# Scores and maxima in halves of the array's rows, and one reduction for two neighbouring banks, in a three-layer transformer kernel

## The chip, the cores and the metric

The kernel runs on all 8 cores of one Trainium2 chip. The cores do not talk to each other: each has one quarter of the tokens of one of two sequences as its own and computes what it needs of the others' itself. The time is that of the slowest core in device microseconds, the median over runs. Each core has TensorE (PE, matrix products into the eight banks of PSUM), VectorE (DVE), ScalarE (ACT), GpSimd (POOL) and SyncE (SP, here the queue that issues transfers).

## The reference

A rotation of x by the exponential of a skew matrix, then three transformer layers on `x` of shape (2, 1024, 288): each is adaptive layer norm, attention with 16 heads of 18 elements, projection, and a feed-forward part (a mixture of 4 experts in the first layer). What the change touches is the attention:

```python
scores = jnp.einsum('blhd,bmhd->bhlm', q * scale, k)
attn = jax.nn.softmax(scores, axis=-1)
o = jnp.einsum('bhlm,bmhd->blhd', attn, v).reshape(b, l, c)
```

The second layer also normalises q and k per head.

## The kernel before

**Layout.** Heads go in four units (quads) of four heads. In a projected tile a head has a strip of 32 partitions, 18 of them used. q and k are split in a high and a low fp32r part (`qh`, `ql`, `kh`, `kl`). A unit has 1,024 queries in two halves (parts; layers 0 and 1 have 8 parts), in layer 2 only the core's own 256 queries (4 parts).

**Maxima.** The softmax subtracts a maximum. For each part, head, tile of 128 queries and half of the keys, one matmul (L1155, layer 2: L1149) writes 128 x 512 scores to one bank, and DVE reduces them to a column of `mx` (L1029). In layers 0 and 1 the matmul takes `qz`, a tile that is zero but for the strip of one head, over all 128 rows. 32 such maxima make a part (16 in layer 2). DVE then combines the halves of keys (`top`, L1042), PE turns the result (task "turn", L1158), DVE negates it into `mh` (L1033), and SP sends it as row 54 into `qr`.

**Scores.** `qr` and `kr` hold, per head, three stacked blocks of 18 rows (high, low, high against high, high, low) and the row of the maximum. In `qr` each of the four heads has its own columns and the rows of the other head of its pair are zero (memset, L861); the matmul (L1180) runs over all 128 rows of `kr`, where two heads lie at rows 0 and 64.

**A step** is one tile of 128 keys of one part. PE's order in it (at the end of `attention`) is: scores of heads 0 and 1 for the next step, a third of the step's tasks, scores of heads 2 and 3, a third of the tasks, the weighing `weigh` of this step (L1194: exponentials times values, four heads in four column quarters of the array), the last third. ACT takes the exponentials of two heads at a time (L894); the scores have four banks (`psS`), one set, so the scores of the next step wait for them. The weighing adds up in `psO`.

**Order.** `Plan` lays out the tasks by hand: in the opening projections, values and the maxima of part 0 in a ring of seven banks; in the steps the maxima of the next part, some four a step (two in layer 2), with the projections of the next unit, in a ring of `RING` = 3 banks (`psM`). A task takes the next bank of the ring, and PE waits until the task that had it before is served (`after`). DVE serves in the same order and counts up `dve_served`. In layers 0 and 1, of 64 steps 53 have maxima (about four each) and the last 11 none.

**Transfers.** SP issues in order: `alone(g)` copies the strips of part g's queries into `qz`, head by head, each behind the last maximum of that head of part g-1; `rows(n)` stacks a unit; `maxima(g)` sends the maxima.

## Time and profile before

| | |
|---|---|
| median of 3 runs | 1536.56 us (1535.56 to 1605.24) |
| profiled execution, span of the slowest core | 1538.1 us |
| PE, DVE, ACT, POOL busy | 84%, 58%, 43%, 19% |
| attention, maxima: reductions (L1029) on DVE | 332.6 us in 520 |
| attention, maxima: matmuls (L1155) | 180.2 us in 469 |
| attention, scores (L1180) | 191.7 us in 640 |
| attention, weighing (L1194) | 159.8 us in 1280 |
| exponentials (L894) on ACT | 285.6 us in 320 |

An engine's busy time is the union of its instructions; matmuls overlap, so the mean of one times their count is more than their busy time. A busy share of the span is a mean over stages: the rotation (to 230 us), attention and feed-forward part of three layers. PEld is PE's loading of weights, which goes on beside its matmuls.

### The profile page before, as it was taken

The page shows a single profiled execution, that of the slowest core. Times are in us where ns is not written, and L with a number is a line of the kernel's source. Part 1 is how long each engine was busy: PE and PEld are TensorE (multiplying, and loading weights), DVE is VectorE, ACT ScalarE, POOL GpSimd, SP SyncE. Part 2 cuts the span into 40 slices and gives each one's busy share as a digit, 9 for nine tenths or more (in the row PEclk, how much of TensorE's full clock was granted, in tenths as well). Part 3 has the DMA queues.
Part 4 walks back from the last instruction along what each step waited for, and adds up shares of the span by engine and source line. Part 5 has one row for each costly group of instructions (what it writes and reads, how often), then busy time and mean ns, then how long its engine had stood idle before and what let it go on. Part 6 is the DMA issues. An engine that isn't in the chain of part 4 may idle for free. (4 is left out here: it accounts for less than half of the span.)

```text
span 1538.1 us, 20284 instructions; the slowest of 8 cores (1516.7 to 1538.1 us)
## 1 busy us (share of the span) xinstructions
PE 1293.9 (84%) x7383; PEld 874.4 (57%) x7383; DVE 892.4 (58%) x2026; ACT 666.6 (43%) x1066; POOL 290.2 (19%) x246
## 2 busy tenths in 40 slices
PE   4778867899999977879899868999999956959895
PEld 1333436555555457778799755655555445956454
DVE  4777858576767253664633566565657345372624
ACT  2333315255556623222233343456565633344463
POOL 1001007000020022450500141101010021047313
PEclk9999968899999977877779888899999977989897
DMA  7212100111202033202000002020202031003120
GB/s 197 71 43 64 36 1 13 43 37 39 53 5 51 1 101 143 81 0 82 1 0 1 1 0 55 4 53 4 52 4 52 1 108 62 1 1 73 45 87 30
DMA packets 21434, 65.26 MB, mean 42 GB/s; under 512 B 6890, under 2 KB 10946, under 8 KB 19416
## 3 DMA queue, kind: packets, MB, share of 16 engines
q1 hardware_dynamic: 19032, 60.43, 13.8%
q0 software_dynamic: 2304, 3.54, 1.0%
q8 instruction: 59, 0.97, 0.3%
q14 instruction: 39, 0.32, 0.1%
HBM read 42.54 MB, written 0.33 MB: 28 GB/s over the span
## 5 line engine op out<-in xcount | busy, mean ns | idle before, releaser
L1029 DVE TENSOR_REDUCE a_stats<-a_psM 128x1 f32<-128x512 f32 x520 | 332.6, 684 | 131.2 <-PE a_psM L1155 114.4
L894 ACT ACTIVATE a_shared<-a_psS 128x1024 f32<-128x1024 f32 (+1 forms) x320 | 285.6, 937 | 209.6 <-PE a_psS L1180 208.9
L1180 PE MATMUL a_psS<-a_qr,a_kr 128*128 128x512 f32 (+1 forms) x640 | 191.7, 391 | 4.7 <-DMA a_qr<-a_mh 3.6
L1669 DVE TENSOR_TENSOR g_gl<-g_g,g_gh 128x512 fp32r<-128x512 f32 (+1 forms) x99 | 79.6, 805 | 197.8 <-ACT g_g L1637 197.6
L1155 PE MATMUL a_psM<-a_kh,a_qz 128*128 128x512 f32 x469 | 180.2, 429 | 8.2 <-ACT a_t L955 4.2
L1194 PE MATMUL a_psO<-a_shared,a_v 128*32 128x512 f32 (+1 forms) x1280 | 159.8, 572 | 1.0 <-ACT a_shared L894 1.0
L1155 PEld LDWEIGHTS a_psM<-a_kh,a_qz 128*128 128x128 f32 x469 | 82.7, 190 | 114.4 <-DVE a_stats L1029 85.5
L1180 PEld LDWEIGHTS a_psS<-a_qr,a_kr 128*128 128x128 f32 x640 | 115.2, 194 | 47.6 <-ACT a_shared L894 19.4
L1636 ACT ACTIVATE g_gh<-g_psU,f_b1e 128x512 fp32r<-128x512 f32 (+1 forms) x63 | 41.5, 659 | 127.8 <-PE g_psU L1698 127.7
L1713 PE MATMUL g_psA<-f_W2H,g_gh 128*128 128x288 f32 x234 | 73.1, 313 | 14.6 <-DVE g_gl L1669 7.7
L449 PE MATMUL r_psR<-r_A,r_sel 128*128 128x288 f32 (+42 forms) x128 | 43.9, 425 | 46.3 <-DVE r_A L355 39.0
L278 ACT ACTIVATE r_scr<-r_psR 64x288 f32<-64x288 f32 (+31 forms) x64 | 24.4, 382 | 119.4 <-PE r_psR L449 119.4
L1713 PE MATMUL g_psA<-f_W2L,g_gh 128*128 128x288 f32 x234 | 72.5, 310 | 0.0
L1713 PE MATMUL g_psA<-f_W2H,g_gl 128*128 128x288 f32 x234 | 72.5, 310 | 0.0
L458 PE MATMUL r_psZ<-r_wc,r_silu 96*1 96x387 f32 x144 | 57.8, 491 | 7.3 <-DMA r_bc<-in_b_cond 7.3
L1636 ACT ACTIVATE g_gh<-g_psU,g_b1e 128x512 fp32r<-128x512 f32 x36 | 24.8, 689 | 89.6 <-PE g_psU L1698 89.6
L1451 PE MATMUL p_ps<-early_wp,room 128*128 128x288 f32 x144 | 48.3, 504 | 12.2 <-DVE early_wp L1369 8.8
L1713 PEld LDWEIGHTS g_psA<-f_W2H,g_gh 128*128 128x128 f32 x234 | 47.8, 204 | 18.7 <-DVE g_gl L1669 9.1
L1376 POOL TENSOR_TENSOR f_W1L<-f_raw,f_W1H 128x2304 fp32r<-128x2304 f32 x3 | 15.8, 5257 | 210.4 <-ACT f_W L1475 210.4
L1194 PEld LDWEIGHTS a_psO<-a_shared,a_v 128*32 128x32 f32 x1280 | 25.6, 109 | 51.3 <-issue 39.1
L1698 PE MATMUL g_psU<-f_XH,f_W1H 128*128 128x512 f32 (+1 forms) x126 | 42.6, 424 | 13.8 <-ACTq L1626 13.8
L1713 PE MATMUL g_psA<-g_W2H,g_gh 128*128 128x288 f32 x144 | 45.0, 312 | 9.7 <-DVE g_gl L1669 9.7
(323 smaller groups left out, 2543.8 us busy)
## 6 DMA issues: line engine op xcount, KB each, us to landing
r_wc<-in_w_cond SPq DMA_DIRECT2D x8, 1306.1 KB
f_raw<-in_w SPq DMA_DIRECT2D x5, 1728.0 KB, 9.3
f_raw<-in_w SPq DMA_DIRECT2D x6, 1296.0 KB, 12.0
room<-in_wqkv SPq DMA_DIRECT2D x3, 2304.0 KB, 10.4
a_qr<-a_qh SPq DMA_DIRECT2D x64, 72.0 KB
a_kr<-a_kh SPq DMA_DIRECT2D x64, 72.0 KB
a_qz<-a_qh SPq DMA_DIRECT2D x64, 36.0 KB
a_qr<-a_ql SPq DMA_DIRECT2D x32, 72.0 KB
```

Source lines behind the costliest of these rows:

```text
L449: pe.matmul(psR[:, s:W], sel[:, :], A[:, s:W], start=True, stop=True).then_inc(row, 1)
L458: r = pe.matmul(psZ[0:NB, (p + c) % 2, 0:CC], silu[:, f, :], wc[:, p, f, c * CC:(c + 1) * CC], start=(f == 0), stop=(f == 2))
L894: act.activation(probs[kt % 2][:, 2 * pr:2 * pr + 2, :], psS[:, 2 * pr:2 * pr + 2, 0:QW], ACT.Exp, scale=SCALE).then_inc(ex, 1)
L1029: r = dve.tensor_reduce(mx[:, e // CPB, e % CPB:e % CPB + 1], ps, AX, ALU.max)
L1155: r = pe.matmul(ps, qz[:, h, t * P:(t + 1) * P], kh[unit % 2][:, keys], start=True, stop=True)
L1180: r = pe.matmul(psS[:, h, 0:QW], kr[n % STACKS][:, h // 2, kt * P:(kt + 1) * P], qr[n % STACKS][:, h, half * QW:(half + 1) * QW], start=Tr ...
L1194: r = pe.matmul(psO[HP * h:HP * (h + 1), 0:QW], v[:, kt, n * P + HP * h:n * P + HP * (h + 1)], probs[kt % 2][:, h, :], start=(kt == 0), st ...
L1451: r = pe.matmul(ps[:, n % 4, 0:C], o, wpg[:, q, :], start=(q == 0), stop=(q == QUADS - 1))
L1636: act.activation(gh[:, g % GS, :], psU[:, g % GS, 0:ch], func, bias=bias)
L1669: dve.tensor_tensor(gl[:, g % GS, :], g32[:, g % GS, :], gh[:, g % GS, :].bitcast(F32), ALU.subtract).then_inc(glow, 1)
L1698: r = pe.matmul(psU[:, g % GS, 0:ch], lhs, rhs, start=(a == 0), stop=(a == len(terms) - 1))
L1713: r = pe.matmul(psA[:, t, 0:C], lhs[:, h % GS, cols], rhs[e % 2][:, kt, :], start=(kt == 0 and a == 0), stop=(kt == KT - 1 and a == 2))
```

## The change

Four edits in one:

- The scores' matmul takes only 55 rows of `kr` and `qr` (heads 0 and 2 rows 0 to 54, heads 1 and 3 rows 64 to 118), in layer 2 the maxima 54 rows likewise. `qr` needs two heads' columns instead of four, and no zeros: its memsets go.
- In layers 0 and 1 the maxima take 64 rows: `qz` becomes two tiles (for odd and even parts) of two columns' sets, heads 0 and 1 in rows 0 to 63, heads 2 and 3 in rows 64 to 127.
- The maxima go in another order: the four heads of one tile of queries and half of keys follow each other, in turn in the lower and upper half of the array's rows. `mx` is laid out by that order, and the combination reads it with other strides.
- Where two successive tasks are maxima in neighbouring banks of one tensor (0 and 1, or 1 and 2 of `psM`), DVE reduces both in one instruction of 128 x 1,024 elements. It waits for the second bank, and counts `dve_served` up by 2 at its end.

The copies into `qz` wait for all maxima of part g-2 and count on one semaphore for all four heads, for which the first maximum of a part waits.

```diff
+        if kind == "max":
+            self.paired[n, e] = "alone"
+            if self.latest == (n, e - 1) and self.paired[self.latest] == "alone" and bank not in (0, RING) and self.banks[use - 1][0] == bank - 1:
+                self.paired[self.latest], self.paired[n, e] = "first", "second"
+        self.latest = (n, e) if kind == "max" else None
...
+    rows_of = lambda h, n: slice(64 * (h % 2), 64 * (h % 2) + n)
...
-        qz = None if few else sb("qz", [P, 4, QW], F32R)
-        qr = [sb(f"qr{i}", [P, 4, queries], F32R) for i in range(STACKS)]
+        qz = [] if few else [sb(f"qz{i}", [P, 2, QW], F32R) for i in range(2)]
+        qr = [sb(f"qr{i}", [P, 2, queries], F32R) for i in range(STACKS)]
...
+        def max_tile(e):
+
+            pair, h = divmod(e, 4)
+            return (h if few else (0, 2, 1, 3)[h]), pair // CPB, pair % CPB
...
-                if g == 0:
-                    sp.wait_ge(zeros_ok, 1)
+                if g < 2:
+                    sp.wait_ge(zeros_ok, g + 1)
+                else:
+                    after(sp, "max", g - 2, NMX - 1)
                 wait_high(sp, n, half)
                 for h in range(4):
-                    if g:
-                        after(sp, "max", g - 1, (h + 1) * CPB * TPW - 1)
                     head = slice(HP * h, HP * h + HD)
-                    sp.dma_start(f(qz[head, h, :]), f(qh[0][head, half * QW:(half + 1) * QW])).then_inc(z_in[h], 16)
+                    sp.dma_start(f(qz[g % 2][head, h % 2, :]), f(qh[0][head, half * QW:(half + 1) * QW])).then_inc(z_in[g % 2], 16)
...
-                    pool.memset(f(qr[i][:, :, :]), 0.0).then_inc(ones_ok, 1)
...
-                if kind in BY_ACT:
+                if kind in BY_ACT or kind == "max" and plan.paired[n, e] == "second":
                     return
+                both = kind == "max" and plan.paired[n, e] == "first"
                 if use is not None:
-                    dve.wait_ge(filled, use + 1)
+                    dve.wait_ge(filled, use + (2 if both else 1))
...
-                    r = dve.tensor_reduce(mx[:, e // CPB, e % CPB:e % CPB + 1], ps, AX, ALU.max)
+                    r = dve.tensor_reduce(mx[:, e:e + (2 if both else 1)], two_banks(use) if both else ps, AX, ALU.max)
...
-                r.then_inc(dve_served, 1)
+                r.then_inc(dve_served, 2 if both else 1)
...
-                        r = pe.matmul(ps, qr[unit][:, h, tokens], kr[unit][:, h // 2, keys], start=True, stop=True)
+                        rows = rows_of(h, MROW)
+                        r = pe.matmul(ps, qr[unit][rows, h // 2, tokens], kr[unit][rows, h // 2, keys], start=True, stop=True)
...
-                        if t == 0 and c == 0:
-                            pe.wait_ge(z_in[h], 16 * (n + 1))
-                        r = pe.matmul(ps, qz[:, h, t * P:(t + 1) * P], kh[unit % 2][:, keys], start=True, stop=True)
+                            pe.wait_ge(z_in[n % 2], 64 * (n // 2 + 1))
+                        rows = slice(64 * (h // 2), 64 * (h // 2 + 1))
+                        r = pe.matmul(ps, qz[n % 2][rows, h % 2, t * P:(t + 1) * P], kh[unit % 2][rows, keys], start=True, stop=True)
...
-                    r = pe.matmul(psS[:, h, 0:QW], kr[n % STACKS][:, h // 2, kt * P:(kt + 1) * P],
-                                  qr[n % STACKS][:, h, half * QW:(half + 1) * QW], start=True, stop=True)
+                    rows = rows_of(h, MROW + 1)
+                    r = pe.matmul(psS[:, h, 0:QW], kr[n % STACKS][rows, h // 2, kt * P:(kt + 1) * P],
+                                  qr[n % STACKS][rows, h // 2, half * QW:(half + 1) * QW], start=True, stop=True)
```

PE's instructions keep their order; what they wait for changes. DVE's change as follows. DVE before, in the steps of layer 0, the maxima of part 3: reductions of one bank (128x1 out), between them those for the sums and outputs of part 1, and at the end the combination.

```order
L1029 TENSOR_REDUCE a_stats<-a_psM 128x1 x19
L1035 RECIPROCAL a_inv<-a_psM 128x16
L1029 TENSOR_REDUCE a_stats<-a_psM 128x1 x4
L1038 TENSOR_TENSOR room<-a_u,a_psM 128x512
L1029 TENSOR_REDUCE a_stats<-a_psM 128x1 x9
L1042 TENSOR_TENSOR a_top<-a_stats 128x16
```

DVE with the change, the steps of layer 0, from the beginning of the maxima of part 3: reductions of two banks are those with 128x2 out.

```order
L1045 TENSOR_REDUCE a_stats<-a_psM 128x2
L1045 TENSOR_REDUCE a_stats<-a_psM 128x1
L1045 TENSOR_REDUCE a_stats<-a_psM 128x2
L1045 TENSOR_REDUCE a_stats<-a_psM 128x1
L1045 TENSOR_REDUCE a_stats<-a_psM 128x2
L1045 TENSOR_REDUCE a_stats<-a_psM 128x1 x3
L1045 TENSOR_REDUCE a_stats<-a_psM 128x2
L1045 TENSOR_REDUCE a_stats<-a_psM 128x1
```

Two-bank and one-bank reductions alternate, three banks at a time; where three lone ones follow each other, a projection has one of the banks between them. PE with the change, the step of layer 0 with the last three maxima of part 3 (with buffer numbers; the last two of them are one reduction): the scores (L1204), the maxima (L1178), the weighing (L1218).

```order
L1204 MATMUL a0_psS<-a0_qr1,a0_kr1 128x512 [waits r_c_got]
L1204 MATMUL a0_psS<-a0_qr1,a0_kr1 128x512
L1178 MATMUL a0_psM<-a0_kh1,a0_qz1 128x512 [waits r_dve_done]
L1204 MATMUL a0_psS<-a0_qr1,a0_kr1 128x512 [waits r_c_got]
L1204 MATMUL a0_psS<-a0_qr1,a0_kr1 128x512
L1178 MATMUL a0_psM<-a0_kh1,a0_qz1 128x512 [waits r_dve_done]
L1218 MATMUL a0_psO<-a0_shared,a0_v 32x512 [waits r_c_got]
L1218 MATMUL a0_psO<-a0_shared,a0_v 32x512 x3
L1178 MATMUL a0_psM<-a0_kh1,a0_qz1 128x512 [waits r_dve_done]
```

The names behind "waits" are those of semaphores' first users; `r_c_got` stands here for the exponentials (`ex`) and `r_dve_done` for `dve_served`. Nothing moved; each maximum stands where it stood, between or behind the same instructions, but the two that one reduction takes can lie on either side of scores (24 of layer 0's 69 pairs in steps), of a weighing (20), or next to each other (25). The opening of a layer has 14 pairs in layers 0 and 1.

## Rows read from the trace of the kernel before

**Rows 1.** The page's head and busy times.
```profile
span 1538.1 us, 20284 instructions; the slowest of 8 cores (1516.7 to 1538.1 us)
PE 1293.9 (84%) x7383; PEld 874.4 (57%) x7383; DVE 892.4 (58%) x2026; ACT 666.6 (43%) x1066; POOL 290.2 (19%) x246
```

**Rows 2.** Windows: stretch; PE, PEld, DVE, ACT, POOL busy us; clock, DMA share, GB/s.
```profile
400.00:500.00 100.00, 94.89 (x583) 53.23 (x585) 71.78 (x120) 59.57 (x66) 7.76 (x5) 1.00 0.15 38
```

**Rows 3.** Timeline of a step, layer 0: start, length, engine, line, idle before.
```profile
401.68 0.73 PE L1155 MATMUL a_psM<-a_kh,a_qz 128*128 128x512 f32 x2
402.22 2.48 DVE L1029 TENSOR_REDUCE a_stats<-a_psM 128x1 f32<-128x512 f32 x4 [0.56 <-PE a_psM L1155]
402.25 0.63 PE L1180 MATMUL a_psS<-a_qr,a_kr 128*128 128x512 f32 x2
402.92 1.94 ACT L894 ACTIVATE a_shared<-a_psS 128x1024 f32<-128x1024 f32 x2 [0.50 <-PE a_psS L1180]
...
403.41 0.39 PE L1155 MATMUL a_psM<-a_kh,a_qz 128*128 128x512 f32 x1
403.73 1.06 PE L1194 MATMUL a_psO<-a_shared,a_v 128*32 128x512 f32 x8
404.72 0.73 PE L1155 MATMUL a_psM<-a_kh,a_qz 128*128 128x512 f32 x2
```

**Rows 4.** Timeline, layer 0's opening: reductions back to back, a wait for a bank.
```profile
280.23 0.68 DVE L1029 TENSOR_REDUCE a_stats<-a_psS 128x1 f32<-128x512 f32 x1
280.83 0.68 DVE L1029 TENSOR_REDUCE a_stats<-a_psS 128x1 f32<-128x512 f32 x1
280.96 0.19 PEld L1155 LDWEIGHTS a_psS<-a_kh,a_qz 128*128 128x128 f32 x1 [0.36 <-DVE a_stats L1029]
280.96 0.50 PE L1155 MATMUL a_psS<-a_kh,a_qz 128*128 128x512 f32 x1
```

**Rows 5.** Timeline, layer 0: eight loads of weights for matmuls of 4 columns.
```profile
406.22 1.09 PEld L1162 LDWEIGHTS a_psM<-sumrow,a_u 128*128 128x128 f32 x8
```

**Rows 6.** Timeline of a step without maxima, layer 0.
```profile
520.34 1.07 PE L1194 MATMUL a_psO<-a_shared,a_v 128*32 128x512 f32 x8
521.34 1.40 PE L1180 MATMUL a_psS<-a_qr,a_kr 128*128 128x512 f32 x4
522.11 1.94 ACT L894 ACTIVATE a_shared<-a_psS 128x1024 f32<-128x1024 f32 x2 [0.16 <-PE a_psS L1180]
522.67 1.06 PE L1194 MATMUL a_psO<-a_shared,a_v 128*32 128x512 f32 x8
```

**Rows 7.** Groups by shape: busy us, mean ns of one, idle before.
```profile
L1194 PE MATMUL a_psO<-a_shared,a_v 128*32 128x512 f32 x1024 | 138.1, 611 | 0.8 <-ACT a_shared L894 0.8
L1651 DVE TENSOR_TENSOR g_tb<-g_psA,f_b 128x288 f32<-128x288 f32 x42 | 16.3, 447 | 6.8 <-PE g_psA L1713 6.8
L1038 DVE TENSOR_TENSOR room<-a_u,a_psM 128x512 f32<-128x512 f32 x16 | 11.0, 687 | 14.9 <-PE a_psM L1081 14.9
```

**Rows 8.** Timeline of PE, steps of layer 2.
```profile
1446.79 0.64 PE L1194 MATMUL a_psO<-a_shared,a_v 128*32 128x256 f32 x8
1447.36 0.50 PE L1149 MATMUL a_psM<-a_kr,a_qr 128*128 128x512 f32 x1
1448.49 0.64 PE L1194 MATMUL a_psO<-a_shared,a_v 128*32 128x256 f32 x8
```

**Rows 9.** Openings: a window of layer 0, copies on SP's queue, memsets of qr.
```profile
265.00:285.00 20.00, 16.22 (x61) 10.30 (x61) 19.64 (x34) 2.39 (x4) 4.90 (x2) 1.00 0.37 92
...
932.89 3.06 SPq L817 DMA_DIRECT2D a_qz<-a_qh  x4
...
L861 POOL MEMSET a_qr<- 128x4096 f32 x4 | 14.3, 3574 | 0.1
```

**Rows 10.** Windows: four-column matmuls in layer 1; steps without maxima.
```profile
1040.00:1050.00 10.00, 10.00 (x57) 8.05 (x57) 3.91 (x8) 4.23 (x5) 0.00 (x0) 0.84 0.01 2
530.00:540.00 10.00, 8.56 (x52) 3.09 (x50) 0.20 (x1) 6.68 (x8) 0.00 (x0) 1.00 0.00 1
```

More of the change, by code:

```diff
@@ L550, in __init__ @@
         self.numbers, self.index, self.bank_user, self.banks = [0, 0], {}, [], []
+        self.paired, self.latest = {}, None
         self.ring, self.last_in = RING + 4, {}
@@ L688, in attention @@
         bv = kr[1][rows_v, 1, 0:QUADS * P] if norm else sb("bv", [HP + 1, QUADS * P], F32R)[:, :]
-        mx = stats[:, :, :].rearrange("p t s -> p (t s)")[:, 0:4 * TPW * CPB].rearrange("p (t c) -> p t c", c=CPB)
+        mx = stats[:, :, :].rearrange("p t s -> p (t s)")[:, 0:4 * TPW * CPB]
         top = sb("top", [P, 4 * TPW])
@@ L712, in attention @@
         m_in = [sem(f"m_in{i}") for i in range(STACKS * HALVES)]
-        z_in = [sem(f"z_in{h}") for h in range(4)]
+        z_in = [sem(f"z_in{i}") for i in range(2)]
         block = ph.enter_context(nc.Block())
@@ L733, in bank, with two_banks @@
             return psM[:, b, :] if b < RING else psS[:, b - RING, :]
+        def two_banks(use):
+            b = plan.banks[use][0]
+            return psM[:, b:b + 2, :] if b < RING else psS[:, b - RING:b - RING + 2, :]
         def after(eng, kind, n, e):
@@ L761, in stack_free, with stack_rows @@
             else:
-                eng.wait_ge(ones_ok, 2 * (n + 1))
-        def stack_rows(eng, n, stacks, per_head, blocks, done):
+                eng.wait_ge(ones_ok, n + 1)
+        def stack_rows(eng, n, stacks, blocks, done):
             for h in range(4):
@@ L768, in stack_rows @@
                     at = 64 * (h % 2) + HD * a
-                    eng.dma_start(f(stacks[n % STACKS][at:at + HD, h // (2 // per_head), :]), f(src[HP * h:HP * h + HD, :])).then_inc(
+                    eng.dma_start(f(stacks[n % STACKS][at:at + HD, h // 2, :]), f(src[HP * h:HP * h + HD, :])).then_inc(
                         done[n % STACKS], 16)
@@ L773, in stack_queries @@
             hi, lo = qh[n % STAGE], ql[n % STAGE]
-            stack_rows(eng, n, qr, 2, (hi, lo, hi), qr_in)
+            stack_rows(eng, n, qr, (hi, lo, hi), qr_in)
         def stack_keys(eng, n):
             hi, lo = kh[n % 2], kl[n % STAGE]
-            stack_rows(eng, n, kr, 1, (hi, hi, lo), kr_in)
+            stack_rows(eng, n, kr, (hi, hi, lo), kr_in)
         def low_weights(eng, done, i, before=0):
@@ L803, in maxima @@
                     row = 64 * (h % 2) + MROW
-                    sp.dma_start(f(qr[n % STACKS][row:row + 1, h, half * QW:(half + 1) * QW]).rearrange("o (t c) -> o t c", c=P),
+                    sp.dma_start(f(qr[n % STACKS][row:row + 1, h // 2, half * QW:(half + 1) * QW]).rearrange("o (t c) -> o t c", c=P),
                                  f(mh[h * TPW:(h + 1) * TPW, :])).then_inc(m_in[g % (STACKS * HALVES)], 16)
@@ L854, in _ @@
         def _(pool):
-            if not few:
-                pool.memset(f(qz[:, :, :]), 0.0).then_inc(zeros_ok, 1)
+            for z in qz:
+                pool.memset(f(z[:, :, :]), 0.0).then_inc(zeros_ok, 1)
             low_weights(pool, w_lo, 0)
@@ L908, in stage_free @@
                     if not few:
-                        for h in range(4):
-                            act.wait_ge(z_in[h], 16 * ((n - 1) * HALVES + c + 1))
+                        act.wait_ge(z_in[c], 64 * n)
                     wait_stacked(act, n - STAGE)
@@ L1038, in serve @@
                     r = dve.tensor_tensor(oT[:, unit, half * QW:(half + 1) * QW], u[:, 0:QW], ps[:, 0:QW], ALU.mult)
-                r.then_inc(dve_served, 1)
-                if kind == "max" and e == NMX - 1:
-                    dve.wait_ge(dve_served, at + 1)
-                    dve.tensor_tensor(top[:, :], mx[:, :, 0], mx[:, :, 1], ALU.max).then_inc(comb, 1)
+                r.then_inc(dve_served, 2 if both else 1)
+                if kind == "max" and e + both == NMX - 1:
+                    dve.wait_ge(dve_served, at + 1 + both)
+                    if few:
+                        by_keys = mx.rearrange("p (t c h) -> p c h t", c=CPB, h=4)
+                        tops = top[:, :].rearrange("p (h t) -> p h t", h=4)
+                    else:
+                        by_keys = mx.rearrange("p (t c a b) -> p c b a t", c=CPB, a=2, b=2)
+                        tops = top[:, :].rearrange("p (b a t) -> p b a t", a=2, b=2)
+                    dve.tensor_tensor(tops, by_keys[:, 0], by_keys[:, 1], ALU.max).then_inc(comb, 1)
             if not norm:
@@ L1048, in bias_rows @@
                 if norm:
-                    dve.wait_ge(ones_ok, 4)
+                    dve.wait_ge(ones_ok, 2)
                 dve.memset(f(bv), 0.0).then_inc(one_ok, 1)
@@ L1143, in fill @@
                     unit, half = divmod(n, HALVES)
-                    h, t, c = e // (CPB * TPW), e // CPB % TPW, e % CPB
+                    h, t, c = max_tile(e)
                     tokens, keys = slice(half * QW + t * P, half * QW + (t + 1) * P), slice(c * CH, (c + 1) * CH)
```

## The prediction

> **What bounds the kernel now.** The page comes first. The profiled execution spans 1538.1 us on core 7, and TensorE (PE) is busy for 84% of it, VectorE (DVE) for 58%, ScalarE (ACT) for 43% [rows 1]. That average mixes stages, so next come the windows by stage: in 400 to 500 us, inside the attention of layer 0, PE is busy 94.89 us of 100 at full granted clock, DVE 71.78, ACT 59.57 [rows 2]. The change touches only the three attentions; what counts there is the loop of steps, 64 in layers 0 and 1 each and 32 in layer 2.
>
> The timeline of one step shows the order [rows 3]. Behind a weighing (L1194) come two maxima (401.68), the first pair of scores (402.25), a maximum, the second pair, a maximum (403.41), the next weighing (403.73), and at 404.72 the same place again: 3.04 us for a step. PE never stands still there. Its terms are: 0.99 us from a weighing to the first matmul behind it; about 0.235 us from one 512-column matmul to the next (two take 0.63 us, one 0.39); the first matmul after a weighing or a wait takes 0.11 more (0.50, [rows 4]) because its weights could not be loaded ahead; 0.32 us from the last matmul to the next weighing. 0.99 + 0.11 + 7 x 0.235 + 0.32 = 3.07, against 3.04 measured. In it DVE reduces four maxima in 2.48 us and then waits 0.56 us for PE; ACT waits 0.50 us before its two exponentials. So PE is the limit, but DVE stands close behind, and all are chained through PE's single queue.
>
> The latency terms of that chain [rows 4]: reductions that follow each other start 0.60 us apart (280.23, 280.83) and last 0.68 us; PE's matmul for that bank starts 0.05 us after the end (280.91 to 280.96); a matmul's end and DVE's start lie 0.04 us apart (401.68 + 0.50 to 402.22, [rows 3]).
>
> **What the change does, part by part.**
>
> *Row halves.* Nothing is removed from PE: 4 scores and the maxima remain, but neighbours now lie in different halves of the array. The trace holds no such pair. Bounds: 0.235 us each as now (no overlap), or down to almost nothing for the second. The nearest row for how fast instructions can follow is the eight loads of 128 weight columns with a 4-column matmul each, 1.09 us for 8, less 0.19 for one: some 0.12 to 0.13 us apart [rows 5]. That different parts of the array do work side by side is shown by the weighing, whose 8 matmuls in column quarters take 1.06 us in all [rows 3] at a mean of 0.61 us for one [rows 7]. I take 0.12 us for a neighbour in the other half and 0.235 us in the same half.
>
> How far would that alone bring a step? Three banks serve the maxima. After a weighing, maximum a (0.99 + 0.11 + 0.39 us), DVE starts (0.04), a's bank is free 0.73 us later (0.68 + 0.05), and the fourth maximum d, which needs that bank, stands before the next weighing (0.11 + 0.32): 0.99 + 0.11 + 0.39 + 0.04 + 0.73 + 0.11 + 0.32 = 2.69 us. So the step falls from 3.04 to 2.69: once PE is quicker, the path is this loop over DVE and a bank. In the 53 steps of a layer that have maxima this is -18.6 us. The 11 steps without maxima take 2.33 us now (520.34 to 522.67), of which ACT's two exponentials are 1.94 us [rows 6]; with scores done earlier they go to between 1.94 and 2.33, about -2 us. Together -20.5 us each in layers 0 and 1.
>
> *Pairs.* One reduction over 1,024 elements instead of two over 512. Its price is not in the trace; from below, no dearer fixed part than now (0.60 us apart, of which the second costs only its elements), from above 2 x 0.60 us. PSUM operands of 288 and 512 elements take 447 and 687 ns, so 1.07 ns an element [rows 7]; 0.68 + 512 x 1.07 ns = 1.23 us long, 1.15 us to the next start. A pair saves DVE 0.05 us. It costs something else: it starts when the *second* bank is filled and gives back *both* at its end, 1.23 + 0.05 = 1.28 us after its start. The banks are used 0, 1, 2, 0, 1, 2, so a pair (0,1) is followed by a lone 2 and again (0,1): the next pair cannot even begin to be filled before the last one ends, and what covers the refill is one single reduction of 0.60 us. What stands on PE between the two fills of a pair decides. The order rows show three placements, in layer 0's steps 20, 24 and 25 times; per start of a pair to the start of the next:
> - the weighing between them: 1.28 + 0.11 + 0.32 + 0.99 + 0.11 + 0.39 + 0.04 = 3.24 us;
> - a pair of scores between them: 1.28 + 0.11 + 0.47 (scores and the second fill at 0.12 or 0.235) + 0.39 + 0.04 = 2.29 us;
> - both right behind a weighing: the weighing begins 0.36 us into the pair before (0.47 for scores and the lone maximum, + 0.32, - 0.43 for that pair's own second fill and start), + 0.99 + 0.11 + 0.12 + 0.39 + 0.04 = 2.01 us.
>
> Four pairs and four lone maxima make three steps: 3.24 + 2 x 2.29 + 2.01 = 9.83 us, or 3.28 us a step against 3.04 us now. While DVE waits across a weighing, the instruction that waits on PE is the fill of bank 0, and behind it in the queue stand scores and weighing, so ACT waits too. DVE is then idle for 9.83 - 4 x 1.15 - 4 x 0.60 = 2.8 us of three steps, against 1.7 now.
>
> *The sum.* Layers 0 and 1: 53 x 0.24 = +12.7, -2 for the steps without maxima, and +2 for the 10 and 14 steps with a projection or spreading, of which a third or so wait for a bank that a pair holds 0.55 us longer (1.28 against 0.73): +12.7 each, +25. Layer 2: a step takes 1.70 us (1446.79 to 1448.49) with its weighing at 0.57 to the next matmul [rows 8]; the weighing between a pair's fills gives 1.28 + 0.11 + 0.32 + 0.57 + 0.54 = 2.82 us, the scores between them some 2.1, so three steps (two pairs) 4.9 us against 5.1: -0.07 x 19 = -1, taken as 0. Openings: layer 0's 32 first maxima are a DVE chain (19.64 us of 20 busy, [rows 9]) with seven banks; 14 pairs x 0.05 = -0.7 us, the same in layer 1. The first maximum now waits for all four copies of queries instead of one; in layer 1 these are issued in 3.06 us from 932.89 [rows 9], so about +1 us there. The dropped memsets of qr (3.57 us each on POOL, [rows 9]) lie beside the normalisation and projections: 0; if that cover were gone they would be a gain of at most 7 us. The second qz lets the copies for part g go out during part g-1, but no matmul waits for them now: 0. Sum: 1538.1 + 25 - 1.4 + 1 = 1563 us for the profiled execution; it stands 1.5 us above the median of 1536.56, so 1561 us.
>
> The Trainium skill speaks against the change too: "TensorEngine Tiling (Array Packing)", PSUM Bottleneck, says that tiling speeds up TensorE but not the evacuation of PSUM, which may become the bottleneck. The trace agrees as far as it can: four reductions are 2.40 us of a 3.04 us step. "TensorE: Matmul & The Clock Gate", Part 3, states that matmuls in different row groups start about 4 ns apart; by that the sum would be some 6 us lower (an estimate from that page), which no run here shows yet.
>
> **The rivals.**
> 1. *The halves gain and the pairs cost nothing.* Were the reductions cheaper in pairs than I think, or PE's reordering to hide the bank waits, the row-half sum remains: 2 x -20.5, -4 in layer 2, -1.4: 1536.6 - 46 = 1490 us (faster). For it: in 3.04 us DVE has 0.56 us free. Against it: the wait of a pair is ordered by the semaphore counts, not by a speed; a lone single (0.60 us) cannot cover a weighing (0.99 us). It decides once the four intervals add up to less than the 9.12 us of three steps now. Half-way cases give 1500 to 1530.
> 2. *No overlap of the halves.* With 0.235 us for every matmul the intervals are 3.24, 1.28 + 0.11 + 0.705 + 0.39 + 0.04 = 2.53 twice, and 2.36: (as 2.01, with 0.235 for each matmul): 10.66 us, 3.55 a step, +0.51 x 106 = +54, and +4 for the steps without maxima that gain nothing, all against 1537: 1595 us. For it: no row shows row halves side by side. Against it: column quarters do run so.
> 3. *The clock.* PE waits more, and the granted clock falls to its lower level, 1.2 GHz, in the steps. The windows show a mean of 0.84 in a stretch in which PE ran the small matmuls for layer 1's variances, and 1.00 in the steps without maxima, where PE waits too [rows 10]. With the matmul and weighing terms nearly doubled, three steps would take some 13.6 us against 9.12: +1.5 x 106 = +159, 1695 us. Against it: those steps without maxima, and the opening of layer 0 (1.00 in [rows 9]), kept the clock.
>
> **How the numbers follow.** My forecast (pairs cost more than halves gain, 1545 to 1575) 0.62; rival 1 with its half-way cases 0.20; rival 2 0.13; rival 3 0.05. The time is that of the likeliest, 1561 us. Range 1512 to 1597: the forecast, rival 2 and the upper half-way cases of rival 1, 0.8 in all; the forecast's own range is 1545 to 1575. Faster by over 2% (below 1506; 2% is about what a measurement of this kernel tells from none) 0.16. Slower by over 2% (above 1567): rivals 2 and 3 and a fifth of the forecast, 0.30. Within 2%: 0.54.
>
> **What would show it.** Right: pair reductions near 1.23 us; scores of two heads starting 0.12 us apart or less; DVE's wait for PE larger than now, mostly before a reduction of two banks, and PE's weight loads for maxima waiting for DVE, which they do not in [rows 3]; steady steps in triples of unequal length adding to 9.8 us; steps without maxima near 2 us. Wrong: steady steps of 2.7 us (rival 1), pairs of matmuls 0.235 us apart (rival 2), a granted clock below 0.9 inside 400 to 500 us (rival 3).

## Result and profile after

The kernel with the change takes 1611.11 us (median of 4 runs, 1608.33 to 1632.39) against 1536.06 before: the ratio is 1.0524 (95% interval 1.0455 to 1.0594), slower by 5%. The prediction was 1561 us with a range up to 1597, so the result lies outside it. In some executions the cores of one die show a lower clock than the others; the ratios leave such executions out, and the trace of pairs_only, in which cores 0 and 1 had it, is read on core 5.

The page of the kernel after, head and busy times, to be held against [rows 1]:

```profile
span 1606.6 us, 20194 instructions; the slowest of 8 cores (1582.7 to 1606.6 us)
PE 1279.7 (80%) x7383; PEld 795.7 (50%) x7383; DVE 874.5 (54%) x1842; ACT 668.1 (42%) x1066; POOL 272.4 (17%) x240
```

PE, DVE and POOL did slightly less, ACT 1.5 us more, and the span is 68.5 us longer: the added time is waiting, or work at a lower clock that overlaps. Windows over the three step loops (first to last weighing), of before and then of after; the third value from the end is the granted clock, 1.00 for 2.4 GHz:

```profile
305.00:537.00 232.00, 219.61 (x1338) 118.77 (x1340) 147.55 (x245) 138.88 (x154) 15.48 (x11) 1.00 0.12 31
980.00:1234.00 254.00, 242.29 (x1739) 136.00 (x1742) 155.65 (x260) 156.44 (x178) 15.22 (x12) 0.97 0.11 26
1430.00:1490.00 60.00, 56.88 (x475) 32.83 (x473) 31.75 (x55) 34.60 (x65) 7.95 (x12) 0.92 0.23 64
```

```profile
305.00:573.00 268.00, 217.70 (x1333) 90.06 (x1332) 144.00 (x176) 139.55 (x154) 15.40 (x11) 0.89 0.11 26
1009.00:1287.00 278.00, 229.85 (x1743) 105.15 (x1743) 153.43 (x192) 157.48 (x179) 15.25 (x12) 0.92 0.10 23
1490.00:1559.00 69.00, 63.70 (x484) 29.99 (x483) 29.91 (x41) 35.38 (x65) 7.25 (x11) 0.68 0.20 56
```

From the start of the first weighing to that of the last the loops grew from 231.6, 253.5 and 59.6 us to 268.1, 277.2 and 67.9: +36.5, +23.7 and +8.3, in all 68.5 us, which is the whole difference. The stretches between them, with the openings, copies and memsets, add up to nothing (on these two cores 7 us less before layer 1's loop and 7 us more before layer 2's). And in every loop the clock is lower; in layer 0 it is 0.88 to 0.95 on the eight cores, against 1.00 on all eight before. Of the clock lost, (1 - clock) times the length gives a measure: 74 us missing after, 12 before. So up to 61 us of TensorE's time can hang on the clock, less where it would have waited anyway.

The eight cores fall to the lower level in different steps, so most steps can be read at 2.4 GHz on some core. The median lengths of such steps, taken over the cores, can be compared with before for 56 of layer 0's 63 and 54 of layer 1's 63: they add up to +14.0 and +11.9 us. So the waits alone cost about 26 us in layers 0 and 1, and some 40 us of the 68.5 came with the lower clock.

Groups of instructions, the reductions, and the weight loads of the maxima with what ended the idle time before them, two lines of before and then two of after:

```profile
L1029 DVE TENSOR_REDUCE a_stats<-a_psM 128x1 f32<-128x512 f32 x520 | 332.6, 684 | 131.2 <-PE a_psM L1155 114.4 <-PE a_psM L1149 15.5
L1155 PEld LDWEIGHTS a_psM<-a_kh,a_qz 128*128 128x128 f32 x469 | 82.7, 190 | 114.4 <-DVE a_stats L1029 85.5 <-ACT a_t L955 8.9 <-issue 7.8
```
```profile
L1045 DVE TENSOR_REDUCE a_stats<-a_psM 128x2 f32<-128x1024 f32 (+1 forms) x357 | 323.1, 931 | 205.5 <-PE a_psM L1178 167.0 <-PE a_psM L1172 20.0 <-PE a_psS L1178 13.1
L1178 PEld LDWEIGHTS a_psM<-a_kh,a_qz 64*128 64x128 f32 x469 | 73.3, 202 | 218.0 <-DVE a_stats L1045 157.0 <-issue 40.7 <-ACT a_t L970 8.7
```

Before, the loads (L1155) stood idle 114.4 us, 85.5 of them for DVE, so they did wait for DVE before the change too, other than the prediction's last paragraph has it. Now 157.0 are for DVE, and DVE waits 167.0 for the maxima (114.4 before): the two wait for each other. The timeline after, two steps of layer 1 at full clock, cut where three dots stand (weighings at 1223.40, 1226.74 and 1230.29):

```profile
1224.39 0.50 PE L1178 MATMUL a_psM<-a_kh,a_qz 64*128 64x512 f32 x2
1224.73 0.40 PE L1204 MATMUL a_psS<-a_qr,a_kr 55*128 55x512 f32 x2
1224.97 0.40 PE L1178 MATMUL a_psM<-a_kh,a_qz 64*128 64x512 f32 x1
1224.97 0.63 PE L1204 MATMUL a_psS<-a_qr,a_kr 55*128 55x512 f32 x2
1225.03 1.82 DVE L1045 TENSOR_REDUCE a_stats<-a_psM 128x2 f32<-128x1024 f32 x2 [0.62 <-PE a_psM L1178]
1226.31 0.50 PE L1178 MATMUL a_psM<-a_kh,a_qz 64*128 64x512 f32 x1 [0.70 <-DVE a_stats L1045]
1226.74 1.06 PE L1218 MATMUL a_psO<-a_shared,a_v 128*32 128x512 f32 x8
...
1228.34 1.82 DVE L1045 TENSOR_REDUCE a_stats<-a_psM 128x2 f32<-128x1024 f32 x2 [1.49 <-PE a_psM L1178]
...
1229.62 0.49 PE L1178 MATMUL a_psM<-a_kh,a_qz 64*128 64x512 f32 x1 [1.15 <-DVE a_stats L1045]
...
1230.29 1.06 PE L1218 MATMUL a_psO<-a_shared,a_v 128*32 128x512 f32 x8
1230.48 1.22 DVE L1045 TENSOR_REDUCE a_stats<-a_psM 128x2 f32<-128x1024 f32 x1 [0.32 <-PE a_psM L1178]
```

Two maxima that start together take 0.50 us, as long as a single one behind a stall in [rows 4]; before, two took 0.73 [rows 3]. So the halves do work side by side. A pair's reduction takes 1.22 us. At 1226.31 PE fills a bank 1.28 us after the pair's start at 1225.03; this fill is the first of the next pair, the weighing lies between it and the second fill, and DVE stands idle 1.49 us until 1228.34. That is the wait priced in the prediction: from this pair's start to the next 3.31 us, with 3.24 worked out; to the one after it, with scores between its fills, 2.14, with 2.29 worked out.

### The profile page after: what moved, and what is told of

It reads as the page before. It is cut to its first block and busy times, and to the rows that moved or that the text cites. A ratio compares the mean times of both kernels' runs of the same rounds, so it can differ in the third digit from the quotient of the medians.

```text
span 1606.6 us, 20194 instructions; the slowest of 8 cores (1582.7 to 1606.6 us)
## 1 busy us (share of the span) xinstructions
PE 1279.7 (80%) x7383; PEld 795.7 (50%) x7383; DVE 874.5 (54%) x1842; ACT 668.1 (42%) x1066; POOL 272.4 (17%) x240
## 5 line engine op out<-in xcount | busy, mean ns | idle before, releaser
L1045 DVE TENSOR_REDUCE a_stats<-a_psM 128x2 f32<-128x1024 f32 (+1 forms) x357 | 323.1, 931 | 205.5 <-PE a_psM L1178 167.0
L1178 PE MATMUL a_psM<-a_kh,a_qz 64*128 64x512 f32 x469 | 177.9, 509 | 65.4 <-DVE a_stats L1045 58.5
L1178 PEld LDWEIGHTS a_psM<-a_kh,a_qz 64*128 64x128 f32 x469 | 73.3, 202 | 218.0 <-DVE a_stats L1045 157.0
L1218 PE MATMUL a_psO<-a_shared,a_v 128*32 128x512 f32 (+1 forms) x1280 | 178.9, 636 | 1.1 <-ACT a_shared L910 1.1
L1204 PE MATMUL a_psS<-a_qr,a_kr 55*128 55x512 f32 (+1 forms) x640 | 168.6, 459 | 8.9 <-DMA a_qr<-a_mh 3.2
L1204 PEld LDWEIGHTS a_psS<-a_qr,a_kr 55*128 55x128 f32 x640 | 84.4, 216 | 44.6 <-ACT a_shared L910 26.4
L1045 DVE TENSOR_REDUCE a_stats<-a_psS 128x2 f32<-128x1024 f32 (+1 forms) x35 | 34.1, 1002 | 38.8 <-PE a_psS L1172 31.9
L1218 PEld LDWEIGHTS a_psO<-a_shared,a_v 128*32 128x32 f32 x1280 | 26.8, 114 | 50.3 <-issue 40.3
```

What stands on the lines that cost most here:

```text
L1045: r = dve.tensor_reduce(mx[:, e:e + (2 if both else 1)], two_banks(use) if both else ps, AX, ALU.max)
L1178: r = pe.matmul(ps, qz[n % 2][rows, h % 2, t * P:(t + 1) * P], kh[unit % 2][rows, keys], start=True, stop=True)
L1204: r = pe.matmul(psS[:, h, 0:QW], kr[n % STACKS][rows, h // 2, kt * P:(kt + 1) * P], qr[n % STACKS][rows, h // 2, half * QW:(half + 1) * QW ...
L1218: r = pe.matmul(psO[HP * h:HP * (h + 1), 0:QW], v[:, kt, n * P + HP * h:n * P + HP * (h + 1)], probs[kt % 2][:, h, :], start=(kt == 0), st ...
```

## Experiments

Two theories after the result. **W** (waits): a pair starts on its second bank and returns both at its end; that price, which the prediction had at 25 us, is larger than thought. **C** (clock): what is more than 25 us comes from a lower granted clock, either since TensorE waits (called I in the expectations) or since it works on half of its rows.

**rows_only: the halves without pairs.**
```diff
-            if self.latest == (n, e - 1) and self.paired[self.latest] == "alone" and bank not in (0, RING) and self.banks[use - 1][0] == bank - 1:
+            if False:
```


> The changed kernel with every maximum reduced alone; the row halves, the new order and the two qz stay. Theory W (what costs is the wait of a pair: DVE starts it only when the second bank is filled and gives both back at its end): the steady step is the loop over DVE and one bank, 2.69 us, and the kernel takes about 1490 us, 3% under before. Theory C (the matmuls in half of the rows themselves bring the granted clock down in the steps): the clock of layer 0's steps stays near the 0.83 of the changed kernel between 300 and 450 us, and the time is over 1520 us. Theory I (the clock falls because PE stands waiting for the pairs): the clock is back near 1.00 in layer 0's steps, and the time as by W.

Measured: 1507.83 us, ratio 0.9812 (0.9789 to 0.9835). Faster than both kernels, but between W's 1490 and C's 1520 us. Its timeline, one step of layer 0, and the window of that layer's loop:

```profile
486.03 1.07 PE L1218 MATMUL a_psO<-a_shared,a_v 128*32 128x512 f32 x8
487.02 0.50 PE L1178 MATMUL a_psM<-a_kh,a_qz 64*128 64x512 f32 x2
487.36 0.40 PE L1204 MATMUL a_psS<-a_qr,a_kr 55*128 55x512 f32 x2
487.55 1.89 DVE L1045 TENSOR_REDUCE a_stats<-a_psM 128x1 f32<-128x512 f32 x3 [0.21 <-PE a_psM L1178]
```
```profile
303.00:524.00 221.00, 201.63 (x1336) 88.32 (x1332) 146.39 (x245) 138.24 (x154) 15.42 (x11) 0.96 0.13 32
```

The steady steps of this run are 2.69 to 2.71 us long, what the prediction had worked out. But the clock is 0.96 here where it was 1.00 (0.95 to 0.98 on the eight cores), and 0.92 and 0.87 in the other loops, where it was 0.97 and 0.92; the gain is 29 us, not 46. So the halves gain, and something in them costs clock.

**pairs_only: the pairs alone, on 128 rows, with the order of before.** Its edit is the change's `paired` and `two_banks`, without the row slices.

> The kernel before with only the pairing: one reduction for two maxima in neighbouring banks, all matmuls over 128 rows, the old order of maxima. Theory W: no gain from the halves, all waits of the pairs: intervals 3.24, 2.53, 2.53, 2.36 us for three steps of 3.55 us, about 1595 us at an unchanged clock. Theory C: the clock in layer 0's steps stays near 1.00, since every matmul has its 128 rows, and the time is at most 1595 us. Theory I: PE waits as in the changed kernel or longer, so the clock falls here as well, and the time is 1600 to 1650 us.

Measured: 1604.54 us, ratio 1.0471 (1.0407 to 1.0534). Core 5:

```profile
301.00:566.00 265.00, 230.76 (x1334) 117.05 (x1332) 144.26 (x176) 140.39 (x154) 15.49 (x11) 1.00 0.11 27
```

The loop of layer 0 takes 264.95 us against 231.61 before, +33, at a granted clock of 1.00, with PE busy 87% of it; over the loops of layers 1 and 2 the clock is 0.99, not lower than before. The time lies in the range of theory I, but the clock did not fall as I says. So pairs cost time by waiting alone, and waiting alone does not lower the clock here. Steady steps are 3.27, 3.55 and 4.01 us, 10.83 for three; the second rival had 10.66 for matmuls that do not overlap.

**pairs_adjacent: only the 25 of layer 0's 69 pairs whose two fills stand directly behind each other.** In `Plan`, pairs with something between their fills become two lone maxima.

> The changed kernel, but in the steps only such maxima are paired whose two fills stand next to each other on PE (25 of layer 0's 69 pairs remain), none with scores or a weighing between. Theory W: an interval of 2.01 us for three maxima is what the step of 2.69 us gives anyway (2.02), so it takes as long as with no pairs at all, about 1490 us. If instead the length of the pair's instruction were the cost, more than a third of the loss would stay: 1520 us or more.

Measured: 1536.05 us, ratio 1.0004 (0.9988 to 1.0021), 0.019 above the run without pairs, where theory W expected no difference. Steps with such a pair last 3.33 us, the others 2.70:

```profile
482.12 0.49 PE L1187 MATMUL a_psM<-a_kh,a_qz 64*128 64x512 f32 x2
...
482.75 2.51 DVE L1054 TENSOR_REDUCE a_stats<-a_psM 128x2 f32<-128x1024 f32 x3 [0.63 <-PE a_psM L1187]
484.03 0.50 PE L1187 MATMUL a_psM<-a_kh,a_qz 64*128 64x512 f32 x1 [0.70 <-DVE a_stats L1054]
484.46 1.06 PE L1227 MATMUL a_psO<-a_shared,a_v 128*32 128x512 f32 x8
```

The pair at 482.75 holds its first bank until 484.03, 1.28 us. The fourth maximum of the step needs that bank and stands ahead of the next weighing. In the prediction's own loop: 0.99 + 0.11 + 0.12 + 0.39 + 0.04 + 1.28 + 0.43 = 3.36 us, where a lone reduction gives the bank back after 0.73. My 2.01 us was a time between pairs; the next lone maximum's wait was not in it.

**late_start and late_release: the two halves of a pair apart.** Two single reductions stand in the place of a pair. In late_start both wait for the second bank (the wait of the change), and each returns its own. In late_release each waits for its own bank, and both are returned at the end; its edit:
```diff
-                    dve.wait_ge(filled, use + (2 if both else 1))
+                    dve.wait_ge(filled, use + 1)
...
-                    r = dve.tensor_reduce(mx[:, e:e + (2 if both else 1)], two_banks(use) if both else ps, AX, ALU.max)
+                    r = dve.tensor_reduce(mx[:, e:e + 1], ps, AX, ALU.max)
+                    if both:
+                        dve.wait_ge(filled, use + 2)
+                        r = dve.tensor_reduce(mx[:, e + 1:e + 2], bank(use + 1), AX, ALU.max)
```


> The changed kernel with the wait of a pair left as it is (DVE waits for the second bank), but two reductions of one bank each, the first of which gives its bank back at once. Theory W: a bank comes free 0.73 us after the start instead of 1.28, so the interval over a weighing falls from 3.24 to 2.69 us and that over scores from 2.29 to 1.74; three steps take 8.1 us again, as without pairs, about 1493 us. If the late start were the whole cost, it would stay near the changed kernel, 1590 to 1611 us.

> The changed kernel's order and pairs, but a pair is two single reductions again: the first starts as soon as its own bank is filled, the second waits for its bank, and both banks are given back only at the end of the second. Starting late alone took 1545.99 us (two single reductions that wait for both banks and give each back at its own end), the whole pair 1611.11, no pairs 1507.83. Theory R (giving back late is the dear half of a pair, since the fourth maximum of a step needs the first bank, which is held 1.28 us after the start instead of 0.73): above 1560 us, steps of 3.3 us where a pair stands behind the weighing, and the fills wait for DVE as in the changed kernel. Theory S (starting late is the dear half, as priced in the prediction by the weighing between the two fills): at or below 1535 us, nearer to 1507.83 than to 1611.

Measured: 1545.99 us, ratio 1.0072 (1.0047 to 1.0098), and 1571.59 us, ratio 1.0182 (1.0137 to 1.0228). Against the run without pairs (0.9812) starting late costs 0.026, returning late 0.037, together 0.063; the whole pair costs 0.071 (1.0524 less 0.9812). Both matter, returning late more. So W's 1493 us for late_start was missed by 53 us, and late_release came out as theory R says. The two prices nearly add up to the pair's. The run with late release shows steps of 2.71, 3.01 and 3.30 us.

**pairs_filled, pairs_filled_full and rows_filled: work in the waits.** Matmuls with zeros are added to the open sum in `psO`: three ahead of a pair's first fill in two thirds of a step, on 64 rows or on 128; or one ahead of the first maximum of the second third, without pairs.
```diff
+                            for _ in range(fillers(plan.paired[task[1], task[2]], third)):
+                                pe.matmul(psO[:, 0:QW], zz[:, 0:P], zz[:, 0:QW], start=False, stop=False)
```


> The changed kernel with three matmuls of 64 rows and 512 columns, all zeros, that add nothing to the weighing's open sum in psO, ahead of each first fill of a pair in the first two thirds of a step, so that PE works where it would wait for a bank. They lengthen no wait of a bank that lasts longer than they do (3 x 0.235 = 0.7 us). Theory W (the waits as such cost what was lost, 69 us over before): the time stays at 1611 or rises, up to 1640. Theory I (the waits as such cost +0.24 us a step, 25 us in layers 0 and 1, and the rest is the granted clock, which fell to 0.89 and 0.92 over the two loops where PE stood): the clock over the loops of layers 0 and 1 comes back to 0.97 or more, the loop of layer 0 takes 240 to 255 us instead of 268, and the kernel 1575 to 1600 us.

> The changed kernel with three zero matmuls ahead of a pair's first fill as in the run with 64-row fillers (1661.34 us, clock 0.895, 0.80 and 0.53 over the three loops), but on all 128 rows. Theory C (it is half-row matmuls that take clock, and the fillers of 64 rows added to them): the clock over layer 1's loop is back at 0.88 or more, and the kernel at or below 1640 us although each change between 128 and 64 rows costs some 0.2 us. Theory N (the rows of a filler make no difference to the clock): 0.80 and 0.53 again in layers 1 and 2, 1660 to 1700 us.

> Row halves without pairs, with one such zero matmul ahead of the first maximum of a step's second third. Without it 1507.83 us, steps of 2.70 us at full clock, granted clock 0.96, 0.92 and 0.87 over the loops of layers 0, 1 and 2. Theory I (PE that waits loses clock, and work in the wait keeps it): clock 0.98 or more in layers 0 and 1, loops some 5 us shorter each, about 1498 us. Theory N (the filler only stands in the queue): steps grow by up to 0.235 us where the maxima's chain has no slack, 1508 to 1530 us, clock as without it or back to 1 with no gain.

Measured: 1661.34 us, ratio 1.0806 (1.0770 to 1.0842); 1661.55 us, 1.0792 (1.0728 to 1.0856); 1539.66 us, 1.0001 (0.9974 to 1.0027). Layer 1's loop with fillers of 64 and then of 128 rows, two kernels:

```profile
1015.00:1336.00 321.00, 283.35 (x1831) 135.75 (x1831) 153.14 (x192) 157.26 (x178) 15.27 (x12) 0.80 0.09 20
```
```profile
1026.00:1321.00 295.00, 257.08 (x1831) 120.02 (x1830) 153.18 (x192) 157.97 (x178) 15.25 (x12) 0.92 0.09 22
```

More work on 64 rows took the clock of layer 1 from 0.92 down to 0.80 on this core (0.80 to 0.89 on the eight); the same work on 128 rows left it at 0.92 (0.91 to 0.93). Layer 0 shows little difference (0.90 both), and layer 2 is at 0.53 and 0.50. PE was busy 86 to 87% of the loops of layers 0 and 1 with the fillers of 128 rows, and 87 and 89% in pairs_only, which kept 1.00 and 0.99. So more work in the waits did not restore the clock, which goes against theory I (the fillers held zeros; other values were not tried), and the two filled kernels differ in the direction of C in one layer of three only. Both kernels are 50 us slower than without the fillers, beyond what any theory had for the first of them. The single filler in rows_filled left the steady steps at 2.70 us and the clock at 0.98 and 0.92 in layers 0 and 1, but 0.67 in layer 2 (0.87 without), whose loop grew by 12 us; the time is above both theories' ranges.

**scores_only: halves for the scores, maxima on 128 rows, no pairs.**
```diff
-                    r = pe.matmul(psS[:, h, 0:QW], kr[n % STACKS][:, h // 2, kt * P:(kt + 1) * P],
+                    r = pe.matmul(psS[:, h, 0:QW], kr[n % STACKS][rows, h // 2, kt * P:(kt + 1) * P],
```


> The kernel before with row halves for the scores alone (and for layer 2's maxima); layers 0 and 1 keep their maxima on 128 rows with zeros, no pairs, the qr and its memsets as before. Theory S (two scores that start together are enough; the loop over DVE and a bank then sets the step, PE needing 0.99 + 0.11 + 5 x 0.235 + 0.32 = 2.60 us): steps of 2.70 us and 1508 to 1514 us, as with the maxima in halves too. Theory M (the maxima on half the rows carry part of the gain, by a cheaper matmul or by the kept clock): steps of 2.8 to 2.9 us, 1518 to 1528 us.

Measured: 1594.79 us, ratio 1.0324 (1.0264 to 1.0384): both theories missed. The timeline of PE, one step between two weighings:

```profile
423.68 0.73 PE L1155 MATMUL a_psM<-a_kh,a_qz 128*128 128x512 f32 x2
424.35 0.50 PE L1181 MATMUL a_psS<-a_qr,a_kr 55*128 55x512 f32 x2
424.78 0.50 PE L1155 MATMUL a_psM<-a_kh,a_qz 128*128 128x512 f32 x1
425.21 0.50 PE L1181 MATMUL a_psS<-a_qr,a_kr 55*128 55x512 f32 x2
425.65 0.50 PE L1155 MATMUL a_psM<-a_kh,a_qz 128*128 128x512 f32 x1
426.08 1.06 PE L1195 MATMUL a_psO<-a_shared,a_v 128*32 128x512 f32 x8
```

Two scores start together (0.50 us for both), but from each group to the next it is 0.43 us, where matmuls of one kind follow each other at 0.235: every change between 128 and 55 rows costs 0.20 us. Four changes cost 0.8 us, two overlapping scores save 0.47, and the step takes 3.39 us instead of 3.04. The Trainium skill states this: "TensorEngine Tiling (Array Packing)", Key Properties, says that changing the tiling mode drains the engine, while changing only the tile does not. The trace agrees. It is why the maxima have to go to halves with the scores, or neither.

The steps of layers 0 and 1 are not all of this run's loss. In layer 2 all its scores and maxima are on 55 and 54 rows as in rows_only, but in the order of before, where successive maxima are of one head and lie in the same half. There the loop takes 79.8 us instead of 59.6, at 1.2 GHz throughout on all eight cores:

```profile
1460.00:1540.00 80.00, 78.79 (x477) 36.82 (x480) 31.70 (x55) 34.87 (x64) 6.46 (x9) 0.50 0.16 47
```

In rows_only, with neighbouring maxima in different halves, the clock of that loop was 0.80 to 0.88 on the eight cores. The order is not all of it: rows_filled has them so too, and one filler a step, and three of its cores also had 0.50 there.

**lower_half: half rows that cannot overlap.**
```diff
-                        r = pe.matmul(ps, qz[:, h, t * P:(t + 1) * P], kh[unit % 2][:, keys], start=True, stop=True)
+                        r = pe.matmul(ps, qz[0:64, h, t * P:(t + 1) * P], kh[unit % 2][0:64, keys], start=True, stop=True)
```


> The kernel before, with scores and maxima reading only rows 0 to 54 and 0 to 63 of their operands for every head. So the matmuls have the row heights of the change, but neighbours share the same rows and cannot run side by side, there are no pairs, and the order, the buffers and the number of matmuls are those of before. It leaves out the heads in the upper half: their maxima and scores come out as zeros. It asks whether half rows by themselves lower the granted clock. Theory C (they do; the kernel with pairs alone kept 1.00 over layer 0's loop on an undisturbed die although TensorE waited, and every kernel with half rows fell to 1.2 GHz for stretches): steps of 3.04 to 3.15 us at full clock, but a granted clock of 0.90 to 0.97 over the loops of layers 0 and 1 against 1.00 and 0.97 before, and 1550 to 1610 us. Theory N (the clock follows from waiting, or from the denser work of two halves): clock 1.00 in layer 0, and 1530 to 1545 us.

Measured: 1809.0 us, ratio 1.1728 (1.1660 to 1.1796). The windows over layer 0's loop and inside it, and the timeline there:

```profile
307.00:653.00 346.00, 334.75 (x1330) 166.07 (x1332) 152.44 (x245) 140.96 (x153) 15.41 (x11) 0.64 0.09 21
540.00:560.00 20.00, 20.00 (x89) 9.59 (x81) 8.70 (x13) 6.14 (x6) 0.00 (x0) 0.50 0.01 2
```
```profile
546.74 1.93 PE L1194 MATMUL a_psO<-a_shared,a_v 128*32 128x512 f32 x8
548.60 1.22 PE L1155 MATMUL a_psM<-a_kh,a_qz 64*128 64x512 f32 x2
549.62 1.05 PE L1180 MATMUL a_psS<-a_qr,a_kr 55*128 55x512 f32 x2
```

Number, order and columns of the matmuls are those of before, and PE is busy 97% of the loop and all of the 20 us from 540 us on; yet the clock is 0.64 in the mean (0.64 to 0.70 on the eight cores), and 1.2 GHz for all of those 20 us. Weighings take 1.93 us instead of 1.06, and steps 5.57 instead of 3.04. At full clock, steps are 3.06 or 3.07. This is theory C, and far beyond the size I gave it: here a busy TensorE that works on half of its rows, in turns that cannot overlap, loses the clock. "TensorE: Matmul & The Clock Gate", Part 1, of the Trainium skill says that the clock follows how busy the engine has been. Taken as the busy share that the trace shows, the measurement differs, and it decides: 97% busy here at 0.64, 87% busy in pairs_only at 1.00. This kernel leaves out the heads of the upper half, which read zeros only, so it does not separate the rows from the data. Layer 2 of scores_only does not have that flaw: it has all heads' values, and its half-row maxima without overlap ran at 0.50. It is one loop of 60 to 80 us, and no run varied the data by itself.

**rows_moved and rows_moved_all: the last maximum of a step from ahead of the weighing to behind it.** In steps of four tasks, and in all steps.
```diff
-                cuts = [len(step) * a // 3 for a in range(4)]
+                cuts = [0, 1, 1, 4] if len(step) == 4 else [len(step) * a // 3 for a in range(4)]
```


> Row halves without pairs, and in every step of four tasks the maximum that stood right before the weighing is issued right behind it, so that three instead of two stand there. Theory L (the loop of the prediction: the fourth maximum needs the bank of the first, which DVE gives back only 2.26 us after the weighing began, and the weighing waits behind it in PE's queue; that makes the 2.70 us of a step): with the fourth maximum behind the weighing the loop is gone, and DVE's four reductions of 0.60 us set the step: 2.40 to 2.50 us. Some 24 such steps in each of layers 0 and 1 save 0.25 us each, 12 us, and the kernel comes to 1490 to 1500 us against 1507.83 without the move. Theory O (the 2.70 us were set by PE's own work or by the scores and exponentials): steps of 2.65 us or more, 1505 us or more.

> The same move, of the last task before the weighing to right behind it, in every step that has three tasks or more, also in those with a projection, sums or spreading, which take 3.7 to 6 us. Theory L: these steps too lose part of a wait for a bank, and it is up to 10 us faster than with the move in the steps of four tasks alone, 1482 to 1498 us. Theory O, or where in those steps PE's own work is the limit: no faster than that run, or slower by up to 5 us where a projection comes later than DVE or ACT want it.

Measured: 1528.35 us, ratio 0.9952 (0.9927 to 0.9976), and 1534.88 us, 1.0001 (0.9977 to 1.0025). Slower than rows_only by 0.014 and 0.019, where theory L expected both to be faster. The timeline of a step of rows_moved:

```profile
331.69 1.07 PE L1218 MATMUL a_psO<-a_shared,a_v 128*32 128x512 f32 x8
332.68 0.73 PE L1178 MATMUL a_psM<-a_kh,a_qz 64*128 64x512 f32 x3
333.02 0.63 PE L1204 MATMUL a_psS<-a_qr,a_kr 55*128 55x512 f32 x2
333.21 2.48 DVE L1045 TENSOR_REDUCE a_stats<-a_psM 128x1 f32<-128x512 f32 x4 [0.45 <-PE a_psM L1178]
...
333.96 0.49 PE L1178 MATMUL a_psM<-a_kh,a_qz 64*128 64x512 f32 x1 [0.31 <-DVE a_stats L1045]
333.96 0.73 PE L1204 MATMUL a_psS<-a_qr,a_kr 55*128 55x512 f32 x2
334.62 1.06 PE L1218 MATMUL a_psO<-a_shared,a_v 128*32 128x512 f32 x8
```

The same loop came back: with three maxima behind the weighing the fourth is the one between the two pairs of scores, it gets its bank at 333.96 (2.27 us after the weighing began, the 2.26 of the prediction's terms), and now a pair of scores too stands behind it, so the step is 2.27 + 0.66 = 2.93 us. The loop is right; what I missed is that moving a maximum moved the wait to one with more queued behind it.

## Why the prediction was wrong

What held:
- Row halves overlap; neighbours start together, and two behind a stall take no longer than one. That answers the second rival. "TensorE: Matmul & The Clock Gate", Part 3, of the Trainium skill states about 4 ns between such starts; the trace agrees within its 0.01 us (a score and a maximum both at 1224.97).
- The step without pairs, a loop over DVE and one bank: worked out 2.69, measured 2.70 us. PE's 0.99, 0.39 and DVE's 0.60 carried over unchanged.
- The pair's reduction: 1.23 worked out, 1.22 measured, and its fill 1.28 us after the start, as worked out.
- The steady steps at full clock: three of after in a row take 2.70 + 3.33 + 3.55 = 9.58 or 3.79 + 2.71 + 3.46 = 9.96 us, worked out 9.83. The last 18 steps of layer 1 that have maxima, at full clock, take 66.55 us against 62.3 before, +0.24 a step, the prediction's term. Over all steps read at full clock it is +14.0 and +11.9 us, worked out +12.7 a layer.
- Openings, copies and memsets: in sum within 1 us, not told apart.

What failed, by the terms of the sum:
- **The clock.** The sum took every term at full clock, and the only case for another was the third rival, all steps at 1.2 GHz, with 0.05. The clock went to its lower level in stretches (loops at 0.89, 0.92, 0.68). The four terms that held give +25 us, and the steps at full clock bear it out with about 26; the loops grew by 68.5. The remaining 44 us lie within the 61 us of clock lost. My argument against that rival was that waiting had not cost clock in [rows 10]. pairs_only bears this out; the cause that I had not on the list is matmuls on half of the rows, as lower_half shows, there with zeros for half of the heads, and layer 2 of scores_only with full data.
- **Layer 2 taken as 0.** It grew by 8.3 us. Its loop has a clock of 0.68, against 0.92; its steps without maxima take 1.73 us at the lower level and 1.05 to 1.44 at the higher.
- **Row halves at -20.5 us per layer.** The step was right, and at full clock rows_only has -17 us in each of layers 0 and 1; with the clock, all three layers and openings gave -29 us instead of -46.
- **The adjacent pair's 2.01 us.** Sound as a distance between pairs, but alone such pairs cost 0.019 of the time, since they delay the fourth maximum. In the full change that wait was counted, as the 1.28 us at the head of the next pair's 3.24, inside the 9.83.

What stays open: why clock falls further with halves and pairs together than with halves alone (0.96 to 0.89 in layer 0). In a waiting step fewer halves overlap, and less work per time is done; filling the waits did not undo it, and no run separates the two. So it is not shown.

## What to carry to other kernels

In these runs matmuls on half of the rows cost clock, most of all where their neighbours lay in the same half (0.64 and 0.50), less where neighbours filled both (0.96, 0.92, 0.87): look at the granted clock of the stretch, not only at the length of the instructions. Move matmuls that follow each other to half rows together or not at all, since each change between 128 and 55 rows cost 0.20 us. With a ring of three banks, count for any instruction that holds two of them when each comes free and what is queued behind the one that waits for it: here one reduction of two banks saved 0.06 us and cost 0.6 us in a step.

## What the runs showed that I had not expected

- The clock depends on more than the busy share of TensorE: 128-row matmuls with waits kept 1.00 at 87% busy; 64-row matmuls in the same half, 97% busy, had 0.64.
- A change between 128-row and 55-row matmuls: 0.43 us to the next instead of 0.235.
- The best kernel is the change without its pairs: 1507.83 us, ratio 0.9812, with a step bound by one bank's way through DVE at 2.70 us. Moving the maximum that waits did not break this bound; a fourth bank was not tried.
